# First attention: the products with v of two key blocks in a row, at every second place

**Profile.** One profiled execution on the slowest core, in us unless ns is written; L12 is line 12 of the kernel. 1 busy time (PEld: TensorE's weight loads), 2 busy tenths in 40 slices (PEclk: granted clock), 3 DMA queues, 4 the chain that ended last, 5 costly groups with the idle time before them and its releaser, 6 DMA issues. The chain is left out here.

```text
span 3610.2 us, 52197 instructions
## 1 busy us (share of the span) xinstructions
PE 3197.4 (89%) x18048; PEld 1971.1 (55%) x18048; DVE 2459.1 (68%) x4614; ACT 1846.4 (51%) x3942; POOL 1413.2 (39%) x967
## 2 busy tenths in 40 slices
PE   8599999979999799899999899898388888887867
PEld 5244444346666555566666555333255556555766
DVE  8488887657767622277777332498799999996623
ACT  2176776836666511166666211356477777774100
POOL 4201111132222211132222211234699999996612
PEclk9699999989999899999999899999699999999888
DMA  5945576010020033000200131244615151512874
GB/s 168 164 63 90 78 97 125 28 38 24 23 62 25 29 151 98 26 23 23 63 25 19 56 96 47 72 152 149 241 59 205 59 205 59 204 59 73 294 232 143
DMA packets 263747, 347.27 MB, mean 96 GB/s; under 512 B 70620, under 2 KB 183242, under 8 KB 262845
## 3 DMA queue, kind: packets, MB, share of 16 engines
q1 hardware_dynamic: 249572, 308.29, 30.7%
q10 hardware_dynamic: 9432, 23.35, 2.0%
q0 software_dynamic: 4480, 12.30, 0.9%
HBM read 227.72 MB, written 112.80 MB: 94 GB/s over the span
## 5 line engine op out<-in xcount | busy, mean ns | idle before, releaser
L2411 POOL TENSOR_TENSOR H_feed<-H_ndu,H_bs 128x1024 f32<-128x1024 f32 x256 | 595.1, 2367 | 5.3 <-DMA H_cs<-between_bc 3.1
L888 ACT ACTIVATE B_probs<-B_p_exp,B_key_bias 128x512 f32<-128x512 f32 (+3 forms) x768 | 394.1, 582 | 159.7 <-PE B_p_exp L950 129.2
L779 DVE TENSOR_REDUCE B_part_max<-B_p_max 128x1 f32<-128x512 f32 (+3 forms) x768 | 374.5, 545 | 78.7 <-PE B_p_max L914 76.2
L1298 ACT ACTIVATE D_probs<-D_scores,D_neg,D_rq 128x256 f32<-128x256 f32 x512 | 282.9, 574 | 255.4 <-DVE D_neg L1219 255.4
L2382 ACT ACTIVATE H_decay<-H_ndt,H_rate 128x1024 f32<-128x1024 f32 x256 | 287.7, 1125 | 199.0 <-DVE H_turning L2464 103.3
L1662 PE MATMUL E_p_ag<-E_hT,FA_w 128*128 128x512 f32 x640 | 284.1, 603 | 1.9 <-ACT E_hT L1618 1.9
L911 PE MATMUL B_p_max<-B_k,B_q 100*128 100x512 bf16 (+3 forms) x768 | 256.3, 340 | 30.0 <-DMA B_q<-in_q_rows 20.1
L947 PE MATMUL B_p_exp<-B_q,B_k 100*128 100x512 bf16 (+3 forms) x768 | 249.6, 329 | 23.1 <-DMA B_q<-B_shift_rows 16.2
L2464 DVE TENSOR_TENSOR_SCAN H_turning<-H_decay,H_feed 128x1024 f32<-128x1024 f32 x112 | 253.5, 2274 | 20.2 <-POOL H_feed L2411 17.4
L2515 PEld LDWEIGHTS H_p_y<-H_minus,H_sT 128*128 128x128 f32 x1792 | 222.4, 198 | 75.9 <-ACT H_sT L2367 56.1
L2515 PE MATMUL H_p_y<-H_minus,H_sT 128*128 128x128 f32 x1792 | 230.9, 285 | 35.7 <-ACT H_sT L2367 35.7
(11 more groups left out here) (276 smaller groups left out, 6812.3 us busy)
## 6 DMA issues: line engine op xcount, KB each, us to landing
H_bs<-between_bc SPq DMA_DIRECT2D x64, 512.0 KB, 7.3
H_cs<-between_bc SPq DMA_DIRECT2D x36, 512.0 KB, 7.6
B_q<-between_q_parts SPq DMA_DIRECT2D x90, 128.0 KB
B_k<-between_k_parts SPq DMA_DIRECT2D x90, 128.0 KB
between_slots_x<-E_clear ACTq DMA_DIRECT2D x4, 2570.0 KB, 18.8
I_xe<-between_slots_x ACTq DMA_DIRECT2D x32, 257.0 KB, 3.0
LA_base<-between_z SPq DMA_DIRECT2D x64, 128.0 KB, 2.2
between_z<-D_z SPq DMA_DIRECT2D x64, 128.0 KB
```

The source lines that it names most:

```text
L779: nc.vector.reduce_max(part_max[:, g % 2, kc, qb, h:h + 1], p_max[:, use % 3, 0:keys], AX.X).then_inc(maxed, 1)
L888: nc.scalar.activation(probs[:, x % PROBS, skip:512], p_exp[:, n % SCORES, skip:512], ACT.Exp, bias=key_bias[:, g % SETS, kb - 4 * Q + 4, ...
L1298: last = nc.scalar.activation(probs[:, place[m], :, :].rearrange("p a b -> p (a b)"), scores[:, place[m], :, :].rearrange("p a b -> p (a b ...
L2411: nc.gpsimd.tensor_tensor(feed[:, n % AHEAD, :], ndu[:, g % 2, :], bs[:, s, :], ALU.mult).then_inc(fed, 1)
```

**Timings so far.**

- time, median of 3: 3612.1 us
- profiled execution: 3612.02 us
- its span in the trace: 3610.2 us
- TensorE (PE) busy, of the span: 3197.4 us (89%)
- VectorE (DVE) busy: 2459.1 us (68%)
- ScalarE (ACT) busy: 1846.4 us (51%)
- GpSimd (POOL) busy: 1413.2 us (39%)
- first and last product with v (`B_p_acc`) starts at: 177.2 and 726.3 us

**Task.**

```python
qkv = x @ W_attn + b_attn
q, k, v = jnp.split(qkv, 3, axis=-1)          # each to (B, H, T, 16)
att = jnp.einsum('bhtd,bhsd->bhts', q, k) / jnp.sqrt(jnp.asarray(D, x.dtype))
att = att + _alibi_causal_mask(T, H, x.dtype)[None]
att = jax.nn.softmax(att, axis=-1)
y = jnp.einsum('bhts,bhsd->bhtd', att, v)
y = y.transpose(0, 2, 1, 3).reshape(B, T, C)
return y @ W_proj + b_proj
```

**Modification.**

`weigh` is called at the seventh place of every eight, for two steps in a row (in the first group once for step 0 alone; the very last step alone, as before). `take` and `give` stand four places later in VectorE's list. The matmuls are the same ones, and nothing else moves.

```diff
@@ VectorE's list
-                    if e == 6 and g:
+                    if e == 10 and g:
                         take(2 * g - 1)
-                    if e == 11 and g:
+                    if e == 15 and g:
                         give(2 * g - 1)
-                    if e == 4 * FIRST + 6:
+                    if e == 4 * FIRST + 10:
                         take(2 * g)
-                    if e == 4 * FIRST + 11:
+                    if e == 4 * FIRST + 15:
                         give(2 * g)
@@ TensorE's list
                 score_T(n, g, at)
-                if at % GH == GH - 2 and (g or at >= GH):
-                    back = STEPS * g + at // GH - 1
-                    weigh(back // STEPS, back % STEPS)
+                if at % (2 * GH) == 2 * GH - 2 and (g or at >= 2 * GH):
+                    for back in range(STEPS * g + at // GH - 2, STEPS * g + at // GH):
+                        weigh(back // STEPS, back % STEPS)
+                elif at == 2 * GH - 2:
+                    weigh(0, 0)
                 for m in beside(g, at):
                     score(m)
```

**Estimate beforehand.** TensorE was taken to set the pace, busy 502.19 of 522 us where the change acts. Pairs save 23 us, waits give back some 11, so 3600 us was predicted, 8 times in 10 between 3588 and 3615.

**After the run.** The edit cost 0.69% of the run time.

The changed kernel took 3636.4 us (median of 6 runs, 3630.5 to 3641.0), the kernel before on the same chip 3611.6 us: a ratio of 1.0069, with a 95% interval of 1.0059 to 1.0080. It is 25 us slower; 3600 us with a range up to 3615 was forecast.

What follows compares the result with a forecast made beforehand.

Steps and rivals of the forecast that it cites:

- the way in and out of a burst costs 0.24 us: At TensorE's bursts of products with v: 0.09 us lost entering, 0.15 leaving; 95 gapless joins save 23 us.
- a dry spell of 0.3 to 0.8 us: During a pair's 1.85 us without scores, VectorE runs dry this long, cannot make it up, and TensorE waits for a bank.
- about half, some 11 us: Part of the 23 us saved that TensorE's waits for banks were estimated to give back.
- perhaps 0.8 us: ScalarE's predicted wait after a pair, once in eight exponentials, in place of 0.60 us after a burst.
- VectorE is the nearer limit: From 205 to 727 us VectorE has less slack than ScalarE: busy 410 of 522 us, with its other work in clumps.
- ScalarE's slack of a quarter: ScalarE, busy 385.95 of 522 us, was said to hold a wait of perhaps 0.8 us once in eight exponentials.
- the copies four places later wait for nothing more: In VectorE's list, the moved copies add no wait, since the products with v also come four places later.
- The strongest way to the other side: VectorE and ScalarE 0.4 us short in nearly every pair: 38 us lost against 23, about 3627 us; slower by over 0.3%: 0.16.

**Why the prediction was wrong.**

The forecast was 3600 us, faster; measured were 3636.4 us, 25 us slower (ratio 1.0069, 1.0059 to 1.0080).

**The main cause.** TensorE's longer unbroken stretch of products with v, 1.85 us in place of 1.00, leaves VectorE and ScalarE, which live on three banks of scores each, dry for a time that neither can make up before the next one. VectorE comes first: TensorE then waits for it before the scores for the maxima, 3.49 us in place of 0.90 in each group of four heads (a mean over seven groups without a projection), 38 us more over the whole attention. Shown by shortening the work of the two engines: the change made a kernel 25 us slower with VectorE's maxima whole, 13.8 us slower with maxima over 128 columns; the pairs alone made it 24.6 us slower with everything whole, 10 to 17 us slower with short maxima (two chips), and 1.4 us slower, level within the measurement, with short maxima and with exponentials over half their columns. Short exponentials alone took only 6.6 us off the changed kernel. So the loss of 25 us goes through the two engines; that even with both of them shortened no time was gained has two further reasons, said below under what ate the rest of the saving.

**That the way in and out of a burst costs 0.24 us and that pairs save it.** Right in mechanism and size. 23 us were forecast; the gaps on the way in and out fell from 2.89 to 1.48 us a group, 1.41 x 16 = 23 us, and 47.4 to 24.6 us counted over all 16. The two bursts of a pair join with 0.03 us between them.

**That a dry spell of 0.3 to 0.8 us would give back "about half, some 11 us".** This is the step that failed: the waits gave back about 48 us, 23 + 25, four times that. Counted in the traces it is 48.7 us: 37.6 before the scores for the maxima, 6.7 before those for the exponentials, 3.5 before projections, 0.9 elsewhere. Two things were sized wrongly. The dry spell on ScalarE was put at "perhaps 0.8 us" without a sum; measured is 1.20 us. Behind the burst the next exponential waits for one score for the maxima (0.29 us), and then starts 0.41 us after its own score (414.70, 414.99 and 415.40 us in the changed kernel). The slack was then taken as a share of the stage (386 of 522 us busy on ScalarE, 410 on VectorE). In the stretches of full width it is smaller: eight exponentials take 4.73 us, and with 1.20 us dry that is 5.93 us, where the kernel before took 5.86 us for the same eight places by the starts of its exponentials (398.26 to 404.12 us). So even ScalarE, the engine with more slack, had no time left in which the saved 0.24 us could appear. VectorE has its copies besides: from 409.25 to 415.19 us in the changed kernel, 5.94 us, its maxima, one `take` (the copy out of the accumulator) and the reciprocal add up to 5.58 us.

**That VectorE is the nearer limit, and that ScalarE's slack of a quarter holds its longer wait.** The order was right, the slack was not: what TensorE lost before the scores for the exponentials rose by 7 us over the attention in the changed kernel. With the maxima short, ScalarE came forward: the same loss rose from 0.90 to 1.54 us a group with the change, or to 1.71 with the pairs and the copies at their old places.

**That the copies four places later wait for nothing more.** True, and not the question. They do not wait, they make others wait. Alone they cost 14.6 us (3625.0 us, 1.0037, 1.0021 to 1.0052), where a plain group lost 1.1 us, 0.7 of it at the place of the shifts of the coming group. The copy back of the even query half came to stand there: 0.70 us more between two maxima, and 1.30 us without a bank for TensorE in the changed kernel. With the pairs in, putting the copies back changed nothing measurable (3634.9 us): the loss moved to another place of the same list.

**The strongest way to the other side.** It told of both engines short by 0.4 us in nearly every pair and a kernel at 3627 us, with a chance of 0.16 for anything slower by over 0.3%. It was the right story. With 3636.4 us measured it was still too mild; its two terms, 23 us saved and 38 us lost, should have been 23 and 48.

**What ate the rest of the saving.** With the work of both engines short, the pairs saved 21 us on the way in and out over the attention, and 17 us of it came back before the scores for the maxima, 4 us before projections and 1 us before the scores for the exponentials. The 17 us stand for the most part where VectorE has other work than maxima and a single burst of TensorE had stood beside it, and none does with pairs: behind a projection TensorE waited 0.9 us just where it had computed a burst before. The 4 us are waits for the stores of the rows that a projection reads. TensorE comes to them over 1 us earlier in the group, and they land 0.8 to 1.0 us later in it, since the loads ahead of them in the queue wait for the last product of the group before, which the pairs make four places late.

The Trainium skill, "Perfetto Trace Analysis", Identifying Performance Opportunities, says that the same gap repeating on the engine that should be saturated can mean that there are too few buffers for the next tile. The trace agrees: the gap recurs in every group of the changed kernel, and a bank that VectorE frees ends 27.1 us of TensorE's idle time before the scores for the maxima, in place of 3.9. That more banks would close the gap no run here shows.

**What stays open.** That more score banks would turn the change into a gain was not tried: three, three and two fill the eight banks of this kernel. The other work of VectorE was not shortened in any run, and the lateness of the products was not run by itself. With one score of each kind put between the two bursts, and the products as late, the kernel took 3630.8 us, 4 us below the plain pairs. In the changed kernel itself 3.5 us more than before stand before projections, and a bank of VectorE's ended the longest of these waits, so the lateness shows in no large wait there.

**What to carry to other kernels.**

Before work on the busiest engine is made into longer blocks, take the longest stretch in which it feeds nobody, add what it must issue before the next consumer can start, and compare the sum with what the consumers have in their banks. Then ask whether consumer time plus dry spell still fits into the period, in the densest stretch and not on average. A fixed place in an in-order list is a resource too: look up what already stands at the place to which something is moved, and what the block that is taken away from its place had covered there. Two parts of a change that share one bottleneck need not add up, so each has to be run alone.

**What the runs showed of the hardware.**

A burst of column-tiled float32 matmuls (four tiles of 32 columns) between matmuls over the whole array costs 0.10 us on the way in and 0.15 us on the way out, with and without pairs and at every width of the moving side from 128 to 512 columns, where no wait for another engine adds to it. One burst of 512 columns takes 1.00 us to the start of the next score, two in a row 1.85 us. The second adds 0.85 us, as long as 4 x 512 columns take at 2.4 GHz, so next to nothing is lost between bursts of the same tiling.

The Trainium skill, "TensorE: Matmul & The Clock Gate", Single matmul latency, gives (398 + N)/2.4 ns for a single bf16 matmul of N columns over the full array at the full clock, which is 379 ns for 512. The trace is close to it: ScalarE, idle and waiting for such a matmul, started 0.41 us after the start of the matmul, which uses 100 of the 128 rows (414.99 to 415.40 us in the changed kernel, 403.71 to 404.12 us in the kernel before), where the hand-over to ScalarE is counted in.

VectorE's reductions did not get longer or shorter with the order of the bursts (545 ns a piece in both kernels, over the whole program). What changed is only when they could start.
